# Order of small work in an attention phase: GpSimd's bias and weight pieces, a text sum, and the second batch's tokens

**Profile.** One profiled execution on the slowest core, in us unless ns is written; L12 is line 12 of the kernel. 1 busy time (PEld: TensorE's weight loads), 2 busy tenths in 40 slices (PEclk: granted clock), 3 DMA queues, 4 the chain that ended last, 5 costly groups with the idle time before them and its releaser, 6 DMA issues.

```text
span 786.8 us, 18112 instructions
## 1 busy us (share of the span) xinstructions
PE 716.0 (91%) x6488; PEld 590.9 (75%) x6488; DVE 603.4 (77%) x2011; ACT 407.4 (52%) x814; POOL 400.9 (51%) x696
## 2 busy tenths in 40 slices
PE   3778989976899999999999999988889999999997
PEld 2667878876767777776677777766578899899896
DVE  4989989987799898999989898987155665565553
ACT  2634553443567776666676666665633324343421
POOL 4669989986165554667755444454522202222200
PEclk9889999998999999999999999999999999999999
DMA  9511212103423333322233333220000000000001
GB/s 303 163 40 54 68 55 68 41 15 98 144 80 97 100 101 97 88 60 79 79 100 99 100 93 83 65 70 2 2 1 27 28 27 1 27 27 27 28 18 37
DMA packets 49362, 53.02 MB, mean 67 GB/s; under 512 B 5985, under 2 KB 46841, under 8 KB 49273
## 3 DMA queue, kind: packets, MB, share of 16 engines
q1 hardware_dynamic: 48697, 51.77, 22.6%
q10 hardware_dynamic: 576, 0.10, 0.1%
HBM read 17.78 MB, written 5.24 MB: 29 GB/s over the span
## 4 chain that ended last, share of the span: by engine, by line
PE 80%; DVE 10%; issue 5%; ACT 3%; POOL 1%; DMA 1%; SPq 0%; DVEq 0%; ACTq 0%
PE psum L109 16%; PE psum L110 15%; PE psum L111 15%; PE psum L768 6%; PE psum L1474 4%; PE psum L1464 3%; PE psum L1428 3%; PE psum L1463 3%; PE psum L1363 2%; PE psum L1356 2%; PE psum L1418 2%; PE psum L1478 2%; PE psum L1437 2%; DVE psum L1250 1%; PE psum L1482 1%
## 5 line engine op out<-in xcount | busy, mean ns | idle before, releaser
L1577 POOL TENSOR_SCALAR_AFFINE_SELECT prob<-prob 128x256 f32<-128x256 f32 x256 | 97.4, 407 | 56.1 <-ACT prob L1145 54.0
L1145 ACT ACTIVATE prob<-psum 128x448 f32<-128x448 f32 x256 | 118.1, 547 | 4.1 <-PE psum L1464 3.5
L1728 ACT ACTIVATE ff_g<-psum,b_gelu 128x512 f32<-128x512 f32 x72 | 49.4, 688 | 114.1 <-PE psum L111 113.0
L1250 DVE CUSTOM_DVE_ANT_0 psum<-psum,mask_m 128x256 f32<-128x256 f32 x256 | 102.6, 463 | 2.2 <-PE psum L1428 1.1
L1733 DVE TENSOR_SCALAR ff_g_hi<-ff_g 128x512 fp32r<-128x512 f32 x72 | 32.9, 457 | 87.0 <-ACT ff_g L1728 87.0
L1061 POOL TENSOR_TENSOR parts<-rest,parts 128x576 bf16<-128x576 f32 x30 | 38.5, 1282 | 97.8 <-ACT parts L1057 97.8
L109 PE MATMUL psum<-w_dn_hi,ff_g_hi 128*128 128x256 f32 x288 | 81.4, 283 | 2.6 <-DVE ff_g_lo L1735 2.6
L110 PE MATMUL psum<-w_dn_lo,ff_g_hi 128*128 128x256 f32 x288 | 81.0, 281 | 0.0
L111 PE MATMUL psum<-w_dn_hi,ff_g_lo 128*128 128x256 f32 x288 | 80.5, 280 | 0.0
L1250 DVE CUSTOM_DVE_ANT_0 psum<-psum,mask_q 128x128 f32<-128x128 f32 x256 | 67.7, 327 | 7.2 <-PE psum L1418 7.2
L1250 DVE DVE_READ_ACCUMULATOR2_ANT nmax<- 128x1 f32 x512 | 72.3, 141 | 0.0
(11 more groups left out here) (230 smaller groups left out, 2170.8 us busy)
## 6 DMA issues: line engine op xcount, KB each, us to landing
q_st<-parts SPq DMA_DIRECT2D x96, 144.0 KB, 2.6
k_st<-parts SPq DMA_DIRECT2D x96, 144.0 KB, 2.6
x_raw<-in_x SPq DMA_DIRECT2D x16, 256.0 KB, 2.7
xt_raw<-in_xt SPq DMA_DIRECT2D x16, 256.0 KB, 2.7
out_h<-ff_out SPq DMA_DIRECT2D x16, 256.0 KB, 2.4
v_rep<-v_txt_dram SPq DMA_DIRECT2D x16, 128.0 KB
fold_up<-in_w_exp SPq DMA_DIRECT2D x1, 1028.0 KB, 9.7
fold_dn<-in_w_con SPq DMA_DIRECT2D x1, 1024.0 KB, 12.3
```

The costliest lines, as they stand in the source:

```text
L1145: act.activation(prob[:, i % HSLOTS], k.psum[:, SCORE_BANKS[i % 3], 0:W_KT1 + S], ACT.Exp).then_inc(s["exp_done"], 1)
L1250: return dve.tensor_tensor_reduce(scores, scores, mask, -1.0, KEEP, ALU.add, ALU.min, out)
L1577: pool.affine_select(out=v, in_=v, compare_op=ALU.is_ge, fill=0.0, base=0, pattern=[[0, 2], [1, P]], channel_multiplier=-1).then_inc(s["se ...
L1728: act.activation(g[:, c % 2], k.psum[:, XU[b.parity][c % 2]], ACT.Gelu, bias=k.b_gelu[:, c:c + 1]).then_inc(s["g_ready"], 1)
```

**Old kernel.**

| what | value |
|---|---|
| median of three runs | 787.67 us (785.62 to 790.34) |
| the profiled execution | 788.81 us, span 786.8 us |
| TensorE (PE) matmul busy | 716.0 us, 91% of the span |
| VectorE (DVE) busy | 603.4 us, 77% |
| ScalarE (ACT) busy | 407.4 us, 52% |
| GpSimd (POOL) busy | 400.9 us, 51% |
| chain that ended last | PE 80%, DVE 10%, issue 5%, ACT 3%, POOL 1% |

**Task.**

```python
h = _L0_tok_ref(x, ...)                      # image tokens: mixing, out projection, layer norm
h = jnp.concatenate([h, txt], axis=1)        # 256 image + 32 text tokens, 256 features
h = h + _L0_attn_ref(_layernorm(h), ...)     # causal, 16 heads of 16
h = h + _L0_ffn_ref(_layernorm(h), ...)      # 256 -> 1024, butterfly, gelu, butterfly, -> 256
```

**Patch.** GpSimd's bias add waits until `rest_xt` of the batch being projected is done (`xnT_lo`), which DVE does after `split_maxima`. The two weight pieces move from the end of a step to a place behind that bias add. Where a batch completes a tile of text, DVE adds the text's residual ahead of the image's and signals it by a semaphore of its own, on which TensorE waits. At the start of attention, ScalarE does the middle parts of the first batch in place of DVE, and `rest_xt` of the second batch stands between the two low parts.

```diff
             if turn.is_step(BATCH + 3):
+                k.attend_first["round_middle"](act, 0)
                 k.attend_second["round_xt"](act)
+                k.attend_first["round_middle"](act, 1)
...
-                k.attend_first["split"](dve)
-                k.attend_second["rest_xt"](dve)
+                k.attend_first["split"](dve, k.attend_second["rest_xt"])
...
-            own = k.h_all[:, b.n * 2:b.n * 2 + 2]
-            last = dve.tensor_tensor(own, k.psum[:, OUT_BANK].rearrange("p (t d) -> p t d", t=2), own, ALU.add)
             if b.n % 4 == 3:
                 own = k.txt[:, b.n // 4]
-                last = dve.tensor_tensor(own, k.psum[:, out_txt_bank(b), 0:D], own, ALU.add)
-            last.then_inc(k.h_done, 1)
+                dve.tensor_tensor(own, k.psum[:, out_txt_bank(b), 0:D], own, ALU.add).then_inc(s["txt_summed"], 1)
+            own = k.h_all[:, b.n * 2:b.n * 2 + 2]
+            dve.tensor_tensor(own, k.psum[:, OUT_BANK].rearrange("p (t d) -> p t d", t=2), own, ALU.add).then_inc(k.h_done, 1)
...
                 if g == 0 and b.n % 4 == 1:
-                    wait_since(pe, k.h_done, b.n - 1)
+                    wait_since(pe, s["txt_summed"], (b.n - 1) // 4)
...
                 pool.wait_ge(s["xn_ready"], b.n + 1)
+                pool.wait_ge(s["xnT_lo"], min(b.n + 4, BATCH))
                 pool.tensor_tensor(own, own, k.rows[:, ATT_BO].unsqueeze(1).broadcast_to([P, 2, D]),
                                    ALU.add).then_inc(s["hb_ready"], 1)
+                if 4 <= b.n < 8:
+                    for i in range(2):
+                        k.split_piece(pool, 2 * (b.n - 4) + i)
...
                 if max_b:
                     put_v_txt(pool, max_b)
-                if 4 <= b.n < 8:
-                    for i in range(2):
-                        k.split_piece(pool, 2 * (b.n - 4) + i)
...
-    def split(dve, b):
+    def split(dve, b, between):
         leave_rest(dve, b, 0)
-        split_middle(dve, b, 0)
         leave_rest(dve, b, 1)
         split_low(dve, b, 0)
-        split_middle(dve, b, 1)
+        between(dve)
         split_low(dve, b, 1)
```

More of the change, by code:

```diff
@@ L883, in attend @@
              "txt_spread head_set seen keep_done ctx_ps ctx_u_done o1_ps rsum_ready ctxn_ready ctxT_ps ctxT_hi ctxT_lo o_ps hb_ready "
-             "masks_set ones_set ones_in st_ready mv_ready ve_ready rstd_ready rn_ready").split()
+             "txt_summed masks_set ones_set ones_in st_ready mv_ready ve_ready rstd_ready rn_ready").split()
     s = {n: sem("att_" + n) for n in names}
@@ L1049, in leave_rest @@
         last.then_inc(s["rest_h"], 1)
-    def split_middle(dve, b, x):
-        dve.wait_ge(s["rest_h"], b.n * 2 + (x + 1))
-        dve.tensor_copy(parts[:, 1, x], rest[:, x].rearrange("p a q -> p (a q)")).then_inc(s["part_m"], 1)
     def round_middle(act, b, x):
@@ L1600, in for_batch @@
                 "rest_xt": lambda dve: rest_xt(dve, b), "project_qk": lambda pe, x: project_qk(pe, b, x),
-                "leave_high": lambda act, x: leave_high(act, b, x), "split": lambda dve: split(dve, b)}
+                "leave_high": lambda act, x: leave_high(act, b, x), "split": lambda dve, between: split(dve, b, between),
+                "round_middle": lambda act, x: round_middle(act, b, x)}
     k.attend_first, k.attend_second = for_batch(Batch(0)), for_batch(Batch(1))
```

**Forecast.** TensorE was taken to bound most of attention, VectorE's chain the steps where GpSimd splits pieces. Gains of 4.6 + 0.7 + 0.9 + 0.7 = 6.9 us, less 0.4 us for collisions, gave 781.2 us, range 777.5 to 785.5 us.

**Outcome.** Run time went down by 0.78%.

The changed kernel takes 781.75 us (median of 7 runs, 780.49 to 783.6), the kernel before, timed beside it, 788.45 us (7 runs, 785.62 to 790.34). The ratio is 0.9922 with a 95% interval of 0.9907 to 0.9937, so it is faster by 0.78%, which is 6.15 us of 788.45 us (the two medians lie 6.7 us apart). The profiled execution took 783.6 us, the longest of its runs, with a span of 781.9 us.

The account below looks back on a forecast made before the run.

Parts of the forecast that it names:

- The mechanism it named: In attention steps with weight pieces, the waits run through VectorE's maxima split, rest_xt and projection; GpSimd's pieces slow the split.
- an allowance of 0.4 us: Taken off the summed gain of 6.9 us for new collisions, which left 781.2 us.
- the main term: Four attention steps with pieces: moving these behind rest_xt brings the steps to the plain period, 4 x 1.16 = 4.6 us.
- The new place: Behind rest_xt, bias and pieces meet mostly VectorE work reading PSUM; little given back was expected there.
- The first step that adds the bias: In attention, one slowed operation less may give about 0.7 us, by 1.11 against 0.41 us.
- the bias's new place: In plain attention steps it gains nothing, since TensorE is still busy turning the context.
- The text's sum first: In three places TensorE waits some 0.6 us less each; half counted, as VectorE is next in line: 0.9 us.
- The start of attention: VectorE loses two casts, but its first low part waits for ScalarE and the image residual stays late: 0.7 us.
- The strongest way to be slower: Pieces stretch the statistics and q and k rests: about 1.5 us in 4 steps, plain steps lose 0.2 each; 793 us.

Follow-up runs that it names:

- The second profiles: The kernel before and the changed kernel, each run once more with nothing changed, for another profile: 789.29 and 783.13 us.

**Why the prediction was right.**

The forecast was 781.2 us with a range of 777.5 to 785.5 us, and 781.75 us was measured. The mechanism it named holds, but one step, worth 1.7 us, was missed. Two terms that were too small by 0.4 us each and an allowance of 0.4 us that was not needed hid most of it, which is luck.

**The main cause: the pieces no longer block the maxima's split.** This was the main term, 4.6 us, worked out as four steps of 23.07 us falling back to 21.91 us. The changed kernel with only its pieces put back at the end of the step took 4.8 us more in the five steps that hold them (115.79 against 110.96 us) and was 0.29% faster than the kernel before where the full change was 0.78% faster. (By these shares the two lie 3.9 us apart and not 4.8: that kernel's trace is 1.1 us longer at the start of attention and 1.6 us shorter at its end, by the clock, as told below.) The split's first operation took 1.17 us there and 0.17 us in the changed kernel. Each operation of the split with two inputs in SBUF ended 0.03 to 0.06 us behind the GpSimd operation that it met.

**The new place is nearly free.** This was argued from the bias, beside which the normalising of the context had kept its 1.01 us. That was thin, since in the kernel before the bias reached only 0.25 us into it (321.92 to 322.17 us). In the changed kernel they overlap for 0.88 us (319.80 to 320.68 us), and it takes 1.01 us still. With the pieces behind rest_xt the statistics took 0.73 us and the two rests 0.94 us, as before, and a step with pieces took 21.90 us where a plain one took 21.88. The 0.4 us taken off for new collisions was not needed.

**The first step that adds the bias: 0.7 us.** It came out at 0.7 us (44.75 to 44.04 us over two steps), and was lost again without the bias's wait (44.79 us). In plain steps the bias's new place was said to gain nothing. The first operation did fall from 0.41 to 0.17 us there, and the period stayed (21.91 and 21.88 us), since rest_xt then waits longer for ScalarE (0.45 us), which follows TensorE.

**The text's sum first: 0.9 us forecast, 1.3 us found.** Between the kernel with only the bias's wait and the pieces moved and the whole change, two text sums are worth 0.87 us (111.83 against 110.96 us) and the third 0.45 us (44.96 against 44.51). TensorE was to wait some 0.6 us less in each place, and half of it was to arrive, as VectorE has the same work and is next in line. It waits 0.50 us less (0.68 to 0.18 us), and some 0.44 us of that arrive: nearly all.

**The start of attention: 0.7 us forecast, 1.1 us in three of five profiles and 0.1 us or nothing in two.** What the order of VectorE's work gives is 0.8 us: TensorE's projection began 14.4 us behind the first rest_xt in all five, and 15.2 us behind it in both profiles of the kernel before. The rest goes with the clock. In both profiles of the changed kernel and in the changed kernel without the bias's wait, the stretch took 37.97 to 37.99 us against 39.06 us. In the two other kernels with the new order (the change without GpSimd's part, and the changed kernel with its pieces put back at the end of the step) it took 38.97 and 39.09 us; there TensorE had its full clock back later.

**The step that was missed: the sum let the rest of the kernel run as before.** The feed-forward part's tail grew from 209.7 to 211.4 us in each of six profiles of kernels with any of the change in them, and stayed at 209.7 us in two of the kernel before. TensorE's granted clock falls there. It can fall at the end of attention too: it did so once in each profile of the kernel before and of the changed kernel, at different places, and not at all in the same two kernels, where that stretch took 53.5 in place of 55.0 us. So from the end of attention on the changed kernel has two such falls where the kernel before has one, and the 1.7 us are the price of the second. In trace intervals: 1.1 + 0.7 + 5.6 (pieces and two text sums) + 0.5 - 1.7 = 6.2 us. The measured 6.15 us have an interval of 5.0 to 7.3 us, so that they agree this closely is luck. Without that loss the change would have been worth about 7.8 us in these traces.

The strongest way to be slower, the pieces stretching the statistics and the rests, did not come about: none of those operations grew.

**What to carry to other kernels.**

GpSimd being mostly idle says nothing of what its work costs: 3.9 us of weight pieces cost 1.2 us of each step, because they met a chain of tiny VectorE operations with two inputs in SBUF that set the end. Put such work beside VectorE work that doesn't grow by it, here the normalising of the context, the statistics and the rests, and hold it there with a semaphore, since the order in GpSimd's program alone kept little more than half of the gain. Judge parts by intervals within one trace, and let the intervals leave no stretch out: traces differ by up to 1.6 us before the changed code begins, and a stretch far behind the change can differ by 1.5 us through the clock alone, so look at the granted clock of every stretch in both kernels.

**What the runs showed of the hardware.**

**TensorE's clock took back 1.7 us.** Some 6 us into the tail TensorE has an idle gap of 2.0 us, in the kernel before (2.02 us) as in the changed one (1.99 us). In the kernel before the granted clock stayed at 1.00 behind it. In the changed kernel TensorE was on its lower level of 1.2 GHz behind the gap. Busy times and granted clock (third number from the end) there:

```profile
576.50:578.50 2.00, 0.09 (x1) 0.00 (x0) 1.09 (x3) 1.41 (x3) 0.90 (x2) 1.00 0.00 0
578.50:580.00 1.50, 1.42 (x9) 1.42 (x10) 1.06 (x3) 0.00 (x0) 0.00 (x0) 0.72 0.07 16
580.00:581.00 1.00, 1.00 (x6) 1.00 (x6) 0.00 (x0) 0.00 (x0) 0.00 (x0) 0.50 0.00 0
581.00:582.00 1.00, 1.00 (x7) 1.00 (x6) 0.00 (x0) 0.00 (x0) 0.00 (x0) 0.50 0.00 0
...
583.00:584.00 1.00, 1.00 (x6) 0.78 (x5) 0.60 (x1) 0.86 (x2) 0.00 (x0) 1.00 0.00 0
```

The work around the gap is the same in both kernels and only comes earlier in the changed one.

Two shorter gaps lie at the end of attention in every kernel: one of 1.26 us, and, some 22 to 24 us later, one of 1.53 us. In the kernel before the clock fell behind the second of these. These lines show its end and the fall:

```profile
548.00:549.00 1.00, 0.25 (x2) 0.25 (x3) 0.70 (x1) 0.00 (x0) 0.00 (x0) 1.00 0.00 0
...
551.00:552.00 1.00, 1.00 (x4) 0.81 (x3) 0.34 (x1) 0.00 (x0) 0.00 (x0) 0.50 0.00 0
```

In the changed kernel it fell behind the first:

```profile
519.00:520.00 1.00, 0.40 (x3) 0.33 (x3) 0.55 (x2) 1.00 (x3) 0.00 (x0) 1.00 0.00 0
...
522.00:523.00 1.00, 1.00 (x7) 1.00 (x6) 1.00 (x8) 0.00 (x0) 0.00 (x0) 0.50 0.26 93
```

The second profiles show the same. In the kernel with only GpSimd's part of the change, and in the changed kernel without the bias's wait, the clock falls where it does in the changed kernel. In the change without GpSimd's part, and in the changed kernel with its pieces put back at the end of the step, it falls behind neither, only behind the gap of 2.0 us. So there is one fall in the kernel before and in the last two, and there are two in the others. What decides behind which gap the clock falls stays open. The other runs have no trace; their mean granted clock was 0.977 to 0.98 in 19 runs of the kernel before and 0.975 to 0.982 in 7 runs of the changed one, so whether the pattern holds in every run is not known.

**The full clock came back at different times behind the same work.** At the start of attention TensorE is idle for some us and then does most of the projection at 1.2 GHz. In the changed kernel's first profile the projection began at 186.12 us. In the changed kernel with its pieces put back at the end of the step it began at 184.70 us, and had the full clock back later, counted from its beginning (some 5.8 against 3.9 us). The same columns, first the changed kernel, then that variant:

```profile
189.00:190.00 1.00, 1.00 (x6) 1.00 (x5) 0.00 (x0) 0.71 (x2) 0.21 (x1) 0.50 0.40 118
190.00:191.00 1.00, 1.00 (x9) 1.00 (x8) 0.00 (x0) 0.89 (x2) 1.00 (x1) 0.97 0.00 0
```

```profile
189.00:190.00 1.00, 1.00 (x6) 1.00 (x6) 0.00 (x0) 0.21 (x1) 0.92 (x2) 0.50 0.01 5
190.00:191.00 1.00, 0.74 (x4) 0.45 (x2) 0.29 (x1) 0.90 (x3) 0.99 (x1) 0.73 0.00 0
```

That goes with the 1.0 to 1.1 us by which the start differs between profiles of kernels that do the same work there.

**Casts of 48 elements were not held up.** Between the blocked operations of the split the casts took 0.20 us beside the pieces and without them. At the start of attention the kernel before had two casts of 576 elements, also with GpSimd at work in that stretch, of 0.49 and 1.51 us. What parts the two was not tried.
